# A Flamingo block: expert gates and second biases as stacked float32r products, and two expert sums moved ahead of the biases

**Profile.** One profiled execution on the slowest core, in us unless ns is written; L12 is line 12 of the kernel. 1 busy time (PEld: TensorE's weight loads), 2 busy tenths in 40 slices (PEclk: granted clock), 3 DMA queues, 4 the chain that ended last, 5 costly groups with the idle time before them and its releaser, 6 DMA issues.

```text
span 209.4 us, 4854 instructions; the slowest of 8 cores (207.8 to 209.4 us)
## 1 busy us (share of the span) xinstructions
PE 201.6 (96%) x1869; PEld 160.5 (77%) x1869; DVE 166.4 (79%) x333; ACT 146.2 (70%) x305; POOL 42.5 (20%) x66
## 2 busy tenths in 40 slices
PE   8799998999999999999999999999999999999993
PEld 8797886544455544444468999998999999999993
DVE  2696899789999899985955988886998787978552
ACT  2374425788878888798834988986888888888450
POOL 8127980002021643508002004100000000000000
PEclk9999999999999999999999999999999999999999
DMA  6873275729930004202300066666266565000001
GB/s 120 271 250 121 114 284 226 302 54 322 327 130 3 0 2 119 88 0 67 136 0 3 0 203 205 200 197 191 53 188 208 185 199 194 0 3 0 0 3 50
DMA packets 7079, 26.27 MB, mean 125 GB/s; under 512 B 1384, under 2 KB 3312, under 8 KB 5008
## 3 DMA queue, kind: packets, MB, share of 16 engines
q1 hardware_dynamic: 7056, 25.96, 38.2%
HBM read 19.98 MB, written 0.26 MB: 97 GB/s over the span
## 4 chain that ended last, share of the span: by engine, by line
PE 80%; ACT 6%; DMA 5%; DVE 4%; SPq 2%; issue 1%; DVEq 0%
PE psum L1358 22%; PE psum L1378 22%; PE psum L1264 13%; PE psum L1139 8%; PE psum L1251 7%; PE psum L1064 5%; DMA wv_raw<-in_wv 4%; ACT prob L619 3%; DVE mx L764 1%; PE psum L1154 1%; ACT o_sb L610 1%; DMA q_st<-qp_hi 1%; PE psum L1169 1%; SPq L197 1%; DVE divided L827 1%
## 5 line engine op out<-in xcount | busy, mean ns | idle before, releaser
L764 DVE TENSOR_REDUCE mx<-psum 128x2 f32<-128x800 f32 (+2 forms) x64 | 61.4, 989 | 6.9 <-PE psum L1139 6.7
L619 ACT ACTIVATE prob<-psum 128x512 f32<-128x512 f32 (+1 forms) x112 | 57.2, 567 | 13.0 <-PE psum L1251 10.6
L891 DVE TENSOR_TENSOR w_lo<-w_raw,w_hi 128x512 fp32r<-128x512 f32 x56 | 38.4, 686 | 12.1 <-ACT w_hi L604 12.0
L1378 PE MATMUL psum<-w_hi,h_hi 128*128 128x256 f32 x128 | 36.1, 282 | 0.0
L1378 PE MATMUL psum<-w_hi,h_lo 128*128 128x256 f32 x128 | 35.9, 281 | 0.0
L1378 PE MATMUL psum<-w_lo,h_hi 128*128 128x256 f32 x128 | 35.8, 280 | 0.0
L1264 PE MATMUL psum<-prob,v_sb 128*17 128x256 f32 (+1 forms) x416 | 35.1, 385 | 0.5
L604 ACT ACTIVATE w_hi<-w_raw 128x512 fp32r<-128x512 f32 x56 | 35.3, 630 | 0.0
L1358 PE MATMUL psum<-xT_hi,w_hi 128*128 128x256 f32 x128 | 33.2, 282 | 0.1
L661 ACT ACTIVATE r_sb<-psum,cols_c 128x256 f32<-128x256 f32 x64 | 30.3, 474 | 4.1 <-PE psum L1358 2.9
L1358 PE MATMUL psum<-xT_hi,w_lo 128*128 128x256 f32 x128 | 32.9, 280 | 0.0
(11 more groups left out here) (182 smaller groups left out, 273.4 us busy)
## 6 DMA issues: line engine op xcount, KB each, us to landing
w_raw<-in_W SPq DMA_DIRECT2D x16, 1024.0 KB, 5.9
k_st<-kp_hi SPq DMA_DIRECT2D x14, 200.2 KB, 2.2
k_st<-kp_lo SPq DMA_DIRECT2D x7, 200.2 KB, 2.3
ctx_raw<-in_ctxT SPq DMA_DIRECT2D x2, 400.0 KB, 8.3
q_st<-qp_hi SPq DMA_DIRECT2D x4, 128.0 KB, 2.3
ctx_raw<-in_ctxT SPq DMA_DIRECT2D x1, 402.0 KB, 6.1
ctx_raw<-in_ctxT SPq DMA_DIRECT2D x1, 399.0 KB, 10.5
k_st<-kp_hi SPq DMA_DIRECT2D x6, 50.0 KB, 1.9
```

The source lines that it names most:

```text
L619: eng.activation(prob[gs % PR][0:r, 0:len(tiles), h, :], score_bank(gs, h)[0:r, 0:S * len(tiles)] .rearrange("p (n s) -> p n s", s=S), ACT ...
L764: eng.tensor_reduce(mx2[:, g % 2, st, :, c], slot_of(item).rearrange("p (h t) -> p h t", h=HG)[:, :, 0:real_width(c)], AX.X, ALU.max).then ...
L891: eng.tensor_tensor(dst, raw, hi.bitcast(fp32), ALU.subtract).then_inc(S_("we_lo"), 1)
L1378: last = eng.matmul(expert_out(e, i), (h_hi, h_lo)[a][j % HR][:, 128 * i:128 * i + 128], w2[e % 2][c][:, f, :], start=(f == 0 and (i == 0 ...
```

**Starting point.**

| | before |
|---|---|
| median of 3 runs | 211.13 us (210.9 to 211.57) |
| the profiled execution, its own time | 211.19 us |
| its span on the slowest core | 209.4 us (8 cores: 207.8 to 209.4) |
| TensorE (PE) busy | 201.6 us, 96% |
| VectorE (DVE) busy | 166.4 us, 79% |
| ScalarE (ACT) busy | 146.2 us, 70% |
| GpSimd (POOL) busy | 42.5 us, 20% |
| share of PE in the chain that ended last | 80% |
| granted TensorE clock, core 2 | 0.998 |

**Computes.**

```python
x = x + tanh(g_xattn) * attention(layernorm(x), ctx, ctx)     # 16 heads, 1601 context rows
x = x + tanh(g_ffn) * ffn(layernorm(x))

# ffn, on rows t, with E = 8 experts, D = 256, F = 1024
gates = entmax_bisect(xt @ Wr + br)                            # [t, 8]
gates = where(gates > 1e-9, gates, 0)
h = relu(einsum('td,edf->etf', xt, W1) + b1)
y = einsum('etf,efd->etd', h, W2) + b2[:, None, :]
out = einsum('etd,te->td', y, gates)
```

**Patch.** The biases `b2` are loaded three times, to partitions 0, 32 and 64 on, of a scratch region (the buffer `rec`) that GpSimd has filled with zeros. In the second attention round GpSimd makes of it one f32r operand of 96 partitions: high, low, high. VectorE makes in two more gate steps a matching operand of the gates: high, high, low, at columns 0, 32 and 64. Each is turned by one f32r matmul against the identity, and one f32r matmul a row tile gives the three products summed. The gates are turned at step 19 and not 18, the bias product follows at step 22 and not 21; the first two experts' rows are added at steps 21 and 22, and the biases behind them at step 24 (before: the biases at 22, the experts at 23 and 24).

```diff
-        b2_sb = buf(es, "b2_sb", [E, D])
+        GB = 32
+        b2_parts = buf(es, "b2_parts", [3 * GB, D], f32r)
+        g_parts = buf(es, "g_parts", [128, ST, 3 * GB], f32r)
+        b2_raw = rec[0:3 * GB, 0:D]
+        gT_parts = buf(es, "gT_parts", [3 * GB, S], f32r)
...
-        GATE_STEPS = 22
+        GATE_STEPS = 24
-        GATES_AT = 18
+        GATES_AT = 19
-        ADD_AT = {max(GATES_AT + 5 + e, 0 if e < NKEEP else (e + 1) * FT + LAG + 1): e for e in range(E - 1)}
+        ADD_AT = {max(GATES_AT + 2 + e, 0 if e < NKEEP else (e + 1) * FT + LAG + 1): e for e in range(E - 1)}
+        BIAS_AT = GATES_AT + 5
...
# SyncE
-                eng.dma_start(b2_sb[:, :], b2).then_inc(S_("late_in"), 16)
+                eng.wait_ge(S_("parts_zero"), 2)
+                for n in range(3):
+                    eng.dma_start(b2_raw[GB * n:GB * n + E, :], b2).then_inc(S_("b2_in"), 16)
                 load_w("o", wo)
...
# GpSimd, at the start, ahead of the fill of q_st
+                eng.memset(b2_raw[:, :], 0.0).then_inc(S_("parts_zero"), 1)
+                eng.memset(g_parts[:, :, :].rearrange("p i e -> p (i e)").bitcast(fp32), 0.0)\
+                   .then_inc(S_("parts_zero"), 1)
...
# GpSimd, behind the split of the maxima
+                    if g == 1:
+                        eng.wait_ge(S_("b2_in"), 48)
+                        eng.tensor_copy(b2_parts[:, :], b2_raw[:, :]).then_inc(S_("b2_hi"), 1)
+                        eng.wait_ge(S_("b2_hi"), 1)
+                        low = slice(GB, GB + E)
+                        eng.tensor_tensor(b2_parts[low, :], b2_raw[low, :], b2_parts[low, :].bitcast(fp32),
+                                          ALU.subtract).then_inc(S_("b2_split"), 1)
+                        eng.wait_ge(S_("b2_split"), 1)
...
# VectorE, the two new gate steps
+                    eng.tensor_copy(g_parts[:, :, :].rearrange("p i (b e) -> p i b e", b=3)[:, :, 0:2, 0:E],
+                                    gate[:, :, :].rearrange("p i (b e) -> p i b e", b=1)
+                                    .broadcast_to([128, ST, 2, E])).then_inc(step, 1)
+                    yield
+                    eng.wait_ge(step, 23)
+                    eng.tensor_tensor(g_parts[:, :, 2 * GB:2 * GB + E], gate[:, :, :],
+                                      g_parts[:, :, 0:E].bitcast(fp32), ALU.subtract).then_inc(step, 1)
+                    yield
...
-                    eng.tensor_copy(gT[:, :], bank[1][0:E, 0:S]).then_inc(S_("gT_made"), 1)
+                    eng.tensor_copy(gT_parts[:, :], bank[1][0:3 * GB, 0:S]).then_inc(S_("gT_made"), 1)
...
-                    if j == GATES_AT + 4:
-                        bias_rows()
                     if j in ADD_AT:
                         (add_kept if ADD_AT[j] < NKEEP else add_rows)(ADD_AT[j])
+                    if j == BIAS_AT:
+                        bias_rows()
...
# TensorE
-                        last = eng.transpose(bank[1][0:E, 128 * i:128 * i + 128], gate[:, i, :], ident[:, :])
+                        last = eng.matmul(bank[1][0:3 * GB, 128 * i:128 * i + 128], g_parts[:, i, :], ident_r[:, :],
+                                          start=(i == 0), stop=True, skip_group_check=True)
...
-                        last = eng.matmul(bank[0][:, D * i:D * i + D], gT[:, 128 * i:128 * i + 128], b2_sb[:, :],
+                        last = eng.matmul(bank[0][:, D * i:D * i + D], gT_parts[:, 128 * i:128 * i + 128],
+                                          b2_parts[:, :],
                                           start=(i == 0), stop=True, skip_group_check=True)
```

More of the change, by code:

```diff
@@ L336, in flamingo_rows, with adds_before @@
         ROUTE_AT = 5
-        GATE_STEPS = 22
+        GATE_STEPS = 24
         ROOT_STEP = 11
-        GATES_AT = 18
-        ADD_AT = {max(GATES_AT + 5 + e, 0 if e < NKEEP else (e + 1) * FT + LAG + 1): e for e in range(E - 1)}
+        GATES_AT = 19
+        ADD_AT = {max(GATES_AT + 2 + e, 0 if e < NKEEP else (e + 1) * FT + LAG + 1): e for e in range(E - 1)}
+        BIAS_AT = GATES_AT + 5
+        def adds_before(e):
+            return ST * (e + (min(j for j in ADD_AT if ADD_AT[j] == e) > BIAS_AT if e < E - 1 else 1))
         def expert_out(e, i):
@@ L591, in _ @@
                 weight_hi("o")
-                eng.wait_ge(S_("late_in"), 48)
+                eng.wait_ge(S_("late_in"), 32)
                 eng.activation(tg[:, :], rows_b[:, GX:GX + 2], ACT.Tanh).then_inc(S_("tanh_made"), 1)
@@ L801, in divide @@
                     item = ("fold", k)
+                    if k == 0:
+                        eng.wait_ge(S_("b2_split"), 1)
                     rows = slice(0, HG * DK * len(folded(k)))
@@ L996, in gate_steps @@
                     yield
+                    eng.wait_ge(step, 22)
+                    eng.wait_ge(S_("parts_zero"), 2)
+                    eng.tensor_copy(g_parts[:, :, :].rearrange("p i (b e) -> p i b e", b=3)[:, :, 0:2, 0:E],
[6 more added lines that the diff above has]
+                    yield
                 gates_in_steps = gate_steps()
@@ L1005, in copy_gates @@
                     eng.wait_ge(S_("gates_turned"), 1)
-                    eng.tensor_copy(gT[:, :], bank[1][0:E, 0:S]).then_inc(S_("gT_made"), 1)
+                    eng.tensor_copy(gT_parts[:, :], bank[1][0:3 * GB, 0:S]).then_inc(S_("gT_made"), 1)
                 def bias_rows():
                     eng.wait_ge(S_("bias_made"), 1)
-                    eng.wait_ge(S_("x2_made"), 1)
+                    eng.wait_ge(S_("x_added"), ST * sum(j <= BIAS_AT for j in ADD_AT))
                     eng.tensor_tensor(x_sb[:, :, :].rearrange("p i d -> p (i d)"),
@@ L1015, in add_expert @@
                 def add_expert(e, i, src):
-                    eng.wait_ge(S_("x_added"), ST * e + i + 1)
+                    if adds_before(e):
+                        eng.wait_ge(S_("x_added"), adds_before(e) - ST + i + 1)
+                    else:
+                        eng.wait_ge(S_("x2_made"), 1)
                     op = eng.scalar_tensor_tensor(x_sb[:, i, :], src, gate[:, i, e:e + 1], x_sb[:, i, :],
@@ L1371, in expert_rows @@
                             else:
-                                eng.wait_ge(S_("x_added"), ST * e)
+                                eng.wait_ge(S_("x_added"), adds_before(e - 2) + ST)
                     eng.wait_ge(S_("h_split"), j + 1)
```

**Predicted.** The prediction took TensorE to bound the kernel from the first expert to the last. Its terms summed as 211.1 - 0.9 + 0.1 = 210.3 us, range 209.9 to 211.2.

**Outcome.** The edit hardly moved the run time (-0.33%).

The changed kernel took 210.41 us (median of 12 runs, 210.26 to 211.03), the one before 211.11 us beside it; the ratio is 0.9967, 95% interval 0.9959 to 0.9974. That is 0.70 us, or 0.33%, faster. Runs in which the cores of a die had a lower granted clock (one of the kernel before: 234.18 us, at 0.82 to 0.84 on one die) are left out of the ratios and of the medians of spans.

A forecast was written before the change was run, and what follows sets the result against it.

The forecast's parts named there:

- TensorE is the bound, so its saving reaches the end: First to last expert: a matmul taken away ahead of TensorE's full stretches moves the end by what it cost.
- The product saves 0.9 us: Bias product: two float32 products cost 1.14 us, as two f32r matmuls 0.23 us, so 0.9 us saved.
- That 96 partitions are used and not 8 should cost nothing: Bias product: using 96 partitions instead of 8 was expected to add no time.
- The turn costs 0 to 0.2 us more: Turn of the gates: 0 to 0.2 us more, as the weights are now 96 columns and the operands f32r.
- VectorE's two steps do no harm: Gate steps ahead of the turn: two of about 0.2 us on tiny tiles; the turn should still find its operand.
- The predicted danger: Full stretch: new steps bring VectorE's low parts late, TensorE waits once an expert step, ending at 211.9 us.
- GpSimd's fills delay the first norm, and that is absorbed: Start: two fills, about 0.5 us, may delay the first norm 0.2 us, absorbed by the value weights' load.

**Why the prediction was right, and where its steps were off.**

The prediction said 210.3 us by a saving on TensorE; 210.41 us was measured. It gave a chance of 0.62 to a gain of more than 0.3%; the measured 0.33%, with its interval of 0.26 to 0.41%, is too near that line to say on which side it lies. The main cause of the gain is that the bias product takes 1.00 us less of TensorE's order (0.25 us instead of 1.25), on an engine that is busy without a break from there to 205 us, just ahead of the last expert matmul: of the 768 expert matmuls, only the hundred around the product and the turn got shorter, from 13.26 to 12.22 us, and the stretch from the first to the last from 92.76 to 91.72 us.

- **TensorE is the bound, so its saving reaches the end: right.** It is busy 12.00 of 12 us (148 to 160 us) and 45.00 of 45 us (160 to 205 us) behind the product after the change too, and the slowest core's span fell by the full 1.00 us, from 209.40 to 208.40 us in the medians.
- **The product saves 0.9 us: the mechanism right, the size too small.** The prediction measured from the last matmul ahead of the product (143.43 us) to the first behind it (144.69). The next start behind that was late too, at 144.91 us: 0.22 us and not 0.12. Counted to there the product cost 1.25 us, and 1.00 us was saved.
- **That 96 partitions are used and not 8 should cost nothing: this step missed.** It is not neutral but a gain. With the product put back to float32 on 96 partitions, everything else as changed, it cost 0.87 us, the expert stretch 92.29 us and the kernel 211.02 us; as f32r on 8 partitions in the kernel before it cost 0.64 us, the stretch 92.13 us and the kernel 210.73 us. So of the 1.00 us, 0.61 to 0.62 come from the form and 0.38 to 0.39 from stacking the operands on more partitions. The prediction gave all of it to the form. In the trace the first load of weights on 8 partitions starts together with its own matmul, and so does the first load on 128 behind them, while an ordinary load, or one on 96, starts 0.11 to 0.12 us ahead. The turn of the router's logits, also on 8 partitions but in another place, shows the same in both kernels. Why those loads wait is open.
- **The turn costs 0 to 0.2 us more: missed by a little.** It was put at 0 to 0.2 us more, with 0.1 us in the sum; it costs 0.03 us less, 0.54 against 0.57 us over the same way.
- **VectorE's two steps do no harm: right.** They took 0.18 and 0.17 us and ended half a microsecond ahead of the turn. The predicted danger, low parts that come late in the stretch from 148 to 160 us, didn't arise: TensorE is busy 12.00 of 12 us there, and VectorE 11.36.
- **GpSimd's fills delay the first norm, and that is absorbed: right, but behind another wait.** The norm's power came at 5.59 us, 0.40 us later and twice what was forecast. The prediction named the value weights' load as what covers it; on the slowest core it was the key weights': ScalarE began to split those at 7.93 us and took up the normalised rows behind them, at 8.56. With the fills moved behind the norm the kernel took 210.40 us, the same. Nor do the loads of the biases hold up the start: with them moved away from the start the kernel took 210.49 us.
- **One term was not in the sum.** The time between the slowest core's span and the measured time grew from 1.79 to 2.02 us. So 1.00 us was gained in the span and 0.23 us lost outside it, which makes 0.77 by these medians, against 0.70 us measured in the changed kernel's own comparison. It stayed at 2.02 us with one load of the biases and not three, at 2.00 and 2.02 with the fills or the loads later, and at 2.04 with the product as float32; it was 1.79 in the kernel before with four more semaphores and 1.77 with the f32r product on 8 partitions. Its cause is open.

The forecast total owes its closeness to two errors that cancel: 0.2 us too little saved in the experts and 0.2 us not foreseen outside the span.

**What to carry to other kernels.**

Small matmuls on a few partitions between large ones can cost more than their columns. Here those on 8 partitions did and those on 96 didn't; where between the two the cost ends was not measured. So they are worth stacking to more partitions, for the parts of a split product above all: the three products and their sum took two ordinary steps here, 0.25 us. Read what a matmul costs from the ordinary start ahead of it to the point where the starts are back in their usual distance, and compare with the plain distance. When a span and a measured time differ by different amounts before and after, keep the two apart, or a gain in one is taken for the other.

**What the runs showed that was not expected.**

- Two f32r matmuls of 256 columns on 8 partitions, between matmuls on 128, make about 0.1 us of extra distance at each of four starts, their own two and the two behind them (0.22 us on average, not 0.12); on 96 partitions they make none. The changed kernel still has such a pair, the float32 turn of the router's logits on 8 partitions at 118.92 us.
- Four fills of one column, four semaphores and one more buffer of 16 bytes a partition made the expert stretch 0.61 us longer, about 1 ns a matmul, on all cores, and the kernel 0.4% slower, more than the change gained. So a gain of this size is to be read by stage. The buffer moves the place of all buffers allocated behind it. That this is what matters is a guess: the buffer wasn't tried alone.
- The time outside the span varies little from run to run (standard deviation 0.03 to 0.05 us) and took two values, about 1.79 and about 2.02 us, by the kernel. What sets it was not found.
